# Second expert layer of experts 1, 2 and 4 as three fp32r products of high and low halves

**Profile.** One profiled execution on the slowest core, in us unless ns is written; L12 is line 12 of the kernel. 1 busy time (PEld: TensorE's weight loads), 2 busy tenths in 40 slices (PEclk: granted clock), 3 DMA queues, 4 the chain that ended last, 5 costly groups with the idle time before them and its releaser, 6 DMA issues.

```text
span 950.7 us, 23627 instructions
## 1 busy us (share of the span) xinstructions
PE 862.4 (91%) x6718; PEld 690.9 (73%) x6719; DVE 708.0 (74%) x2864; ACT 553.7 (58%) x1167; POOL 430.3 (45%) x430
## 2 busy tenths in 40 slices
PE   8998988889776699999999989899999999999998
PEld 7787877777665599999999989555555555555564
DVE  5888878888643599777777778888777777777763
ACT  4788877778633365665656654555544544554454
POOL 3256767767744715240010043555555565545310
PEclk9999999999975799999999999999999999999999
DMA  4511121113100566666565652333333333333322
GB/s 128 159 40 59 54 63 47 54 57 99 35 27 25 155 193 198 172 179 175 163 173 167 172 165 73 98 115 107 115 110 116 123 112 112 123 110 109 103 84 90
DMA packets 102415, 105.95 MB, mean 111 GB/s; under 512 B 27103, under 2 KB 86385, under 8 KB 100177
## 3 DMA queue, kind: packets, MB, share of 16 engines
q1 hardware_dynamic: 91808, 86.36, 30.3%
q0 software_dynamic: 8880, 18.19, 6.1%
q10 hardware_dynamic: 1664, 0.66, 0.2%
HBM read 79.94 MB, written 25.23 MB: 111 GB/s over the span
## 4 chain that ended last, share of the span: by engine, by line
PE 38%; issue 14%; POOL 8%; DVE 4%; another core or an unknown queue 2%; ACT 0%; POOLq 0%; DVEq 0%; ACTq 0%
PE banks L2240 15%; PE banks L2277 9%; POOL expert_rows L1546 5%; PE banks L2403 3%; PE banks L2395 3%; PE banks L2371 2%; PE banks L2252 2%; POOL xb_c L1556 1%; PE banks L2309 1%; POOL rs_c L1564 1%; DVE xn_c L1920 1%; DVE base_all L1929 0%; DVE st_d L1937 0%; PE banks L2298 0%
## 5 line engine op out<-in xcount | busy, mean ns | idle before, releaser
L1546 POOL DMA_INDIRECT expert_rows<-slots_out,slot_c x128 | 144.9, 1132 | 97.2 <-DVE ys L1790 67.0
L371 POOL DMA_INDIRECT slots_in<-flat,slot_now x120 | 120.3, 1002 | 39.1 <-issue 39.1
L2240 PE MATMUL banks<-xT_hi,w_hi 128*128 128x256 f32 (+1 forms) x426 | 125.7, 295 | 0.9 <-issue 0.9
L2240 PE MATMUL banks<-xT_hi,w_lo 128*128 128x256 f32 (+1 forms) x426 | 119.7, 281 | 0.0
L2240 PE MATMUL banks<-xT_lo,w_hi 128*128 128x256 f32 (+1 forms) x426 | 119.3, 280 | 0.0
L2277 PE MATMUL banks<-w_sb,prod 128*128 (+1 forms) x852 | 106.7, 274 | 0.4 <-DVE prod L1816 0.4
L2277 PEld LDWEIGHTS banks<-w_sb,prod 128*128 128x128 f32 (+1 forms) x852 | 101.0, 191 | 0.9 <-issue 0.6
L2240 PEld LDWEIGHTS banks<-xT_hi,w_hi 128*128 128x128 f32 (+1 forms) x426 | 75.1, 176 | 1.6 <-issue 1.6
L2240 PEld LDWEIGHTS banks<-xT_lo,w_hi 128*128 128x128 f32 (+1 forms) x426 | 75.4, 177 | 0.0
L2240 PEld LDWEIGHTS banks<-xT_hi,w_lo 128*128 128x128 f32 (+1 forms) x426 | 75.2, 176 | 0.0
L1611 ACT ACTIVATE w_hi<-w_raw 128x684 fp32r<-128x684 f32 x71 | 54.9, 773 | 31.5 <-PE banks L2240 24.2
(11 more groups left out here) (313 smaller groups left out, 2414.9 us busy)
## 6 DMA issues: line engine op xcount, KB each, us to landing
gate_bc<-gates_dram SPq DMA_DIRECT2D x16, 1536.0 KB
w_raw<-in_w SPq DMA_DIRECT2D x71, 342.0 KB
xs<-slots_in SPq DMA_DIRECT2D x71, 128.0 KB
slots_out<-ys SPq DMA_DIRECT2D x71, 128.0 KB
base_all<-in_x SPq DMA_DIRECT2D x16, 256.0 KB
out<-ob SPq DMA_DIRECT2D x16, 256.0 KB
slots_in<-zrow SPq DMA_DIRECT2D x20, 128.0 KB
adjt<-in_adj_t SPq DMA_DIRECT2D x32, 64.0 KB
```

The source lines that it names most:

```text
L371: G.indirect_dma_start(out=slots_in, out_offset=bass.IndirectOffsetOnAxis(ap=slot_now0[p][:, n:n + 1], axis=0), in_=flat[p][:, n // 2, :], ...
L1546: G.indirect_dma_start(out=rows[p][:, n, :], out_offset=None, in_=slots_out[0:filled(g) * R, :], in_offset=bass.IndirectOffsetOnAxis(ap=sl ...
L2240: last = T.matmul(banks[bank][0:m, half * R:(half + 1) * R], ww[:, par, n * HIDP + c * P:n * HIDP + c * P + m], xx[:, par, :], start=q == ...
```

**Timings so far.**

| quantity | value |
|---|---|
| device time, median of 3 (lowest to highest) | 959.17 us (958.35 to 964.08) |
| profiled execution, its own time | 952.56 us |
| profiled execution, span of the core | 950.7 us |
| mean granted TensorE clock, share of full speed | 0.959 |
| busy PE / PEld / DVE / ACT / POOL over the span | 91% / 73% / 74% / 58% / 45% |
| busy PE / DVE / ACT / POOL from 800 to 820 us | 18.26 / 14.89 / 10.20 / 12.89 us of 20 |
| fp32 products of the second layer (L2395), one pass 128x512 | 592 ns, with overlap |
| POOL addition 128x512 (L1556), mean | 1281 ns |
| ScalarE bias and ReLU 128x512 (L1637) | 0.67 to 0.69 us |

**Reference program.**

```python
def _L1_gnn_ref(x, adj, weight, bias):
    d_inv_sqrt = (jnp.sum(adj, axis=-1) + 1e-05) ** (-0.5)
    adj_norm = d_inv_sqrt[..., :, None] * adj * d_inv_sqrt[..., None, :]
    support = jnp.einsum('bni,io->bno', x, weight)
    return jnp.einsum('bnm,bmo->bno', adj_norm, support) + bias

def _L1_ffn_ref(features, router_w1, ..., expert_b3):
    rh = jax.nn.relu(features @ router_w1 + router_b1)
    expert_logits = jax.nn.softmax(rh @ router_w2 + router_b2, axis=-1)
    top_w, top_i = jax.lax.top_k(expert_logits, TOP_K)      # 2 of 6
    routing_weights = jax.nn.softmax(top_w, axis=-1)
    h1 = jax.nn.relu(jnp.einsum('bsd,edh->bseh', features, expert_w1) + expert_b1)
    h2 = jax.nn.relu(jnp.einsum('bseh,ehf->bsef', h1, expert_w2) + expert_b2)   # the layer that changes
    expert_out = jnp.einsum('bsef,efo->bseo', h2, expert_w3) + expert_b3
    sel = jnp.take_along_axis(expert_out, top_i[:, :, :, None], axis=2)
    return jnp.sum(sel * routing_weights[..., None], axis=2)

x = x + _L1_gnn_ref(_layernorm(x), adj, ...)
x = x + _L1_ffn_ref(_layernorm(x), ...)
```

**Patch.** The second-layer products of experts 1, 2 and 4 become three fp32r products each, high by high, high weights by low activations and low weights by high activations. POOL prepares the halves of those weights once. For each group ScalarE writes the high half of h1 straight from PSUM with a second activation, and the low half is the difference of h1 and its high half, computed by POOL for experts 2 and 1 and by VectorE for expert 4. ScalarE's `ra1` moves ahead of `gTc`, `ra4` moves ahead of `rb0`, and some waits on the reuse of the h1 tiles change. The tiles for the halves of h1 are those that held the halves of weights and tokens in the stage before.

```diff
--- before.py
+++ after.py
@@ -1257,6 +1257,8 @@
             rb1, rw2, rb2 = sb("rb1", [P, 1]), sb("rw2", [P, 8]), sb("rb2", [P, 8])
             ew1_hi, ew1_lo = sb("ew1_hi", [P, NE1 * C], f32r), sb("ew1_lo", [P, NE1 * C], f32r)
             ew2, ew3 = sb("ew2", [P, NE1 * C]), sb("ew3", [P, NE1 * C])
+            HALVED = (1, 2, 4)
+            ew2_hi, ew2_lo = sb("ew2_hi", [P, 3 * C], f32r), sb("ew2_lo", [P, 3 * C], f32r)
             eb1, eb2 = sb("eb1", [P, NE1]), sb("eb2", [P, NE1])
             eb3, eb3_hi, eb3_s = sb("eb3", [P, C]), sb("eb3_hi", [P, C], f32r), sb("eb3_s", [P, C], f32r)
             mhalf = sb("mhalf1", [P, NG * TG])
@@ -1292,6 +1294,8 @@
             rk, ohr, gate = sb("rk", [P, TG, 2]), sb("ohr_c", [P, TG, 2, 8]), sb("gate", [P, TG, 32])
             h1 = [w[:, 1, 0:2, :].rearrange("p c r -> p (c r)") for w in (act1, prod)] + [sb("h1_2", [P, GT])[:, :]]
             h2 = [f[:, :, :].rearrange("p t c -> p (t c)") for f in flat] + [act1[:, 0, 0:2, :].rearrange("p c r -> p (c r)")]
+            h1_hi, h1_lo = ([b[:, i, 0:GT] for b in (w_hi, w_lo) for i in range(2)][k::2] + [x[:, :, :].rearrange("p u r -> p (u r)")]
+                            for k, x in ((0, xT_hi), (1, xT_lo)))
             h2g = [xs[:, 0:2, :, :].rearrange("p u t c -> p (u t c)"), ys[:, :, :, :].rearrange("p u t c -> p (u t c)"),
                    prod[:, 0, 0:2, :].rearrange("p c r -> p (c r)")]
             oT = sb("oT", [P, GT])
@@ -1316,14 +1320,15 @@
                               "st1 mv1 var1 rstd1 f3 f3T hi lo rh rhr logits "
                               "etop ep gateT gTc eb oTc oT ob")
 
-            per = {n[0].rstrip("012345"): Steps(sem("per_" + n[0]), " ".join(n)) for n in (
+            per = {n[1].rstrip("012345"): Steps(sem("per_" + n[0]), " ".join(n)) for n in (
                 ("a4", "a2", "a1", "a0", "a3", "a5"),
-                ("ra2", "ra0", "ra1", "ra3", "ra4", "ra5"),
+                ("ra2", "ra0", "ra1", "ra4", "ra3", "ra5"),
                 ("b0", "b1", "b2", "b3", "b4", "b5"),
                 ("rb0", "rb1", "rb2", "rb4", "rb3", "rb5"),
-                ("m0", "m1", "m2", "m3", "m4", "m5"),
+                ("lo4", "m0", "m1", "m2", "m3", "m4", "m5"),
                 ("c0", "c1", "c2", "c3", "c4", "c5"))}
 
+            halved = Steps(sem("halved"), "lo2 lo1")
             router = Steps(sem("router"), "lg top dtop z zr pk dp topi e1 topf rk0 oh rk1 ohr gate ghi glo")
 
             def reused(engine, by, n, g):
@@ -1519,12 +1524,18 @@
                         pool.wait_ge(ld_w, 16 * NW)
                         for high, w in ((ew1_hi, ew1), (rw1_hi, rw1), (eb3_hi, eb3)):
                             G.tensor_copy(high[:, :], w[:, :]).then_inc(prepared, 1)
-                        pool.wait_ge(prepared, 4)
+                        ew2_halved = ew2[:, C:3 * C], ew2[:, 4 * C:5 * C]
+                        ew2_parts = [(ew2_hi[:, s], ew2_lo[:, s], w) for s, w in zip((slice(0, 2 * C), slice(2 * C, 3 * C)), ew2_halved)]
+                        for high, low, w in ew2_parts:
+                            G.tensor_copy(high, w).then_inc(prepared, 1)
+                        pool.wait_ge(prepared, 6)
+                        for high, low, w in ew2_parts:
+                            G.tensor_tensor(low, w, high.bitcast(f32), ALU.subtract).then_inc(prepared, 1)
                         for low, w, high in ((ew1_lo, ew1, ew1_hi), (rw1_lo, rw1, rw1_hi), (eb3_s, eb3, eb3_hi)):
                             G.tensor_tensor(low[:, :], w[:, :], high[:, :].bitcast(f32), ALU.subtract).then_inc(prepared, 1)
-                        pool.wait_ge(prepared, 7)
+                        pool.wait_ge(prepared, 11)
                         G.tensor_copy(eb3_s[0:16, :], eb3_hi[0:16, :].bitcast(f32)).then_inc(prepared, 1)
-                        pool.wait_ge(prepared, 8)
+                        pool.wait_ge(prepared, 12)
 
                     def gt(n, g, p):
 
@@ -1570,8 +1581,19 @@
                                 pool.wait_ge(at["f3"], g)
                             G.tensor_tensor(rs_b[:, :], var_b[:, :], mhalf[:, 0:TG], ALU.pow).then_inc(at["rstd1"], 1)
 
+                    def lo_of(n, g):
+
+                        if g is not None:
+                            i = HALVED.index(n)
+                            pool.wait_ge(per["ra"].sem, per["ra"].at(f"ra{n}", g))
+                            if has(g - 1):
+                                pool.wait_ge(per["b"].sem, per["b"].at(f"b{n}", g - 1))
+                            G.tensor_tensor(h1_lo[i], h1[n % 3][:, :], h1_hi[i].bitcast(f32), ALU.subtract).then_inc(halved.sem, 1)
+
                     def body(g, p):
                         gt(7, g[1], p[1])
+                        lo_of(2, g[3])
+                        lo_of(1, g[3])
                         if isinstance(g[0], int) and g[0] == 2:
                             for n in range(4):
                                 gt(n, 2, p[0])
@@ -1633,7 +1655,21 @@
 
                         if g is not None:
                             act.wait_ge(per["a"].sem, per["a"].at(f"a{n}", g))
-                            reused(act, "b", n, g)
+                            if n in (0, 3):
+                                reused(act, "b", n, g)
+                            elif n == 5:
+                                act.wait_ge(halved.sem, halved.at("lo2", g))
+                            elif n == 4:
+                                act.wait_ge(halved.sem, halved.at("lo1", g))
+                            elif has(g - 1):
+                                if n == 1:
+                                    act.wait_ge(per["m"].sem, per["m"].at("lo4", g - 1))
+                                else:
+                                    act.wait_ge(per["b"].sem, per["b"].at("b5", g - 1))
+                            if n in HALVED:
+                                if n != 2 and has(g - 1):
+                                    act.wait_ge(per["b"].sem, per["b"].at(f"b{n}", g - 1))
+                                S.activation(h1_hi[HALVED.index(n)], banks[B_A[n]][:, :], ACT.Relu, bias=eb1[:, n:n + 1])
                             S.activation(h1[n % 3][:, :], banks[B_A[n]][:, :], ACT.Relu, bias=eb1[:, n:n + 1]).then_inc(per["ra"].sem, 1)
 
                     def rb(n, g):
@@ -1701,14 +1737,14 @@
                         tT_(later(g[0], 1))
                         ra(0, g[1])
                         rb(5, g[2])
+                        ra(1, g[1])
                         gTc(g[1], p[1])
-                        ra(1, g[1])
+                        ra(4, g[1])
                         rb(0, g[1])
                         ra(3, g[1])
                         oTc(g[2])
                         rb(1, g[1])
                         hi(later(g[0], 1), p[0])
-                        ra(4, g[1])
                         ra(5, g[1])
                         rb(2, g[1])
                         rhr(g[0])
@@ -1721,7 +1757,7 @@
                     blocks(act, block_of, 1)
                     hi(0, 0)
                     S.preload_act_table(ACT.Exp)
-                    act.wait_ge(prepared, 8)
+                    act.wait_ge(prepared, 12)
                     sweep(act, body)
 
                 @block.vector
@@ -1980,6 +2016,15 @@
                             reused(dve, "c", n, g)
                             V.tensor_tensor(h2g[n % 3][:, :], h2[n % 3][:, :], gate_bc[p][:, n, :], ALU.mult).then_inc(per["m"].sem, 1)
 
+                    def lo_of(n, g):
+
+                        if g is not None:
+                            i = HALVED.index(n)
+                            dve.wait_ge(per["ra"].sem, per["ra"].at(f"ra{n}", g))
+                            if has(g - 1):
+                                dve.wait_ge(per["b"].sem, per["b"].at(f"b{n}", g - 1))
+                            V.tensor_tensor(h1_lo[i], h1[n % 3][:, :], h1_hi[i].bitcast(f32), ALU.subtract).then_inc(per["m"].sem, 1)
+
                     def lg_(g):
                         if g is not None:
                             dve.wait_ge(at["logits"], g + 1)
@@ -2102,6 +2147,7 @@
                         add0(later(g[1], 2), p[1])
                         f3_(later(g[2], 1))
                         add1(later(g[1], 2), p[1])
+                        lo_of(4, g[3])
                         ob_(g[4])
                         lo(later(g[2], 1), p[2])
                         st0(later(g[1], 2))
@@ -2174,7 +2220,7 @@
                         elif k == 15:
                             pick(1, 1)
                         elif k == LOOPED:
-                            dve.wait_ge(prepared, 8)
+                            dve.wait_ge(prepared, 12)
                             add0(0, 0)
                         elif k == LOOPED + 1:
                             add1(0, 0)
@@ -2221,7 +2267,7 @@
                     def first_group(t):
 
                         if t == 0:
-                            pe.wait_ge(prepared, 8)
```

(17 more changed lines are left out.)

**Estimate beforehand.** TensorE was taken to set most of each last-stage step, with a wait for ScalarE's copy of aT; the mean of -1.6 and +4.5 us, about +1.5 us, gave 961 us, range 951 to 971.

**Effect.** Change in run time: +1.9%.

The changed kernel takes 979.43 us (median of 10 runs) against 962.41 us for the kernel before in the same series; the ratio is 1.0186, 95% interval 1.0145 to 1.0226. It is slower by about 17 to 18 us; 961 us had been forecast, with a range from 951 to 971 us.

A forecast was written before the change was run, and what follows sets the result against it.

The forecast's parts named there:

- VectorE's added subtraction: Last stage: VectorE's one added subtraction should fit into its idle time.
- The sum of the work: Last stage: mean of -1.6 us if aT's copy follows TensorE and +4.5 us if it follows ep, about +1.5 us.
- the turn from one group to the next: Turn of a step: if aT's copy follows ep by a fixed time, ten middle steps each gain 0.45 us, +4.5 us.
- one half of the forecast: The case where aT's copy follows ep by a fixed time, +4.5 us; the other, following TensorE, gave -1.6 us.
- 0.70 us expected: TensorE, experts 1, 2 and 4: three fp32r products take about 0.70 us against 0.86 us, saving 0.16 us per expert.
- The transposes behind expert 1: TensorE behind expert 1: output transposes wait for their copy, so only some 0.1 of 0.16 us can come through.
- The wait for the features' low half: Behind experts 2 and 3 TensorE already stands 0.63 us for f_lo; a shorter expert 2 lengthens that wait.
- ScalarE's extra eviction: ScalarE, expert 2: the added 0.69 us eviction stands ahead of ep, so ep comes about 0.7 us later.
- the first layer of expert 0: Expert 0's first layer needs the bank expert 2's eviction reads, and starts perhaps 0.15 us later.
- POOL's subtraction for expert 1: POOL's two added subtractions, 1.28 us each by its addition of the same shape, should fit into idle time.
- The slow way out that was named: All of ep's delay reaches ten steps and TensorE's longer idle time lowers its clock: 10 x 1.2 us, near 971 us.

**Why the prediction was wrong.**

**The main cause was not in the forecast.** It priced the work that moved between the engines and the waits behind it. The step that failed is the one that let VectorE's added subtraction fit into idle time and cost nothing. The subtractions with their waits, in the loop and in the steps written out ahead of it, made VectorE's loop three instructions longer and let it begin five later. The change costs some 18 us because VectorE, with the loop in that place, stands still at each of its returns; the runs point to code that is fetched anew. At each of the loop's four returns VectorE stands twice, 2.5 to 4.1 us each, with nothing to wait for: 26.6 us in the trace of the changed kernel and none there in that of the kernel before. Moving that loop 24 instructions on, by memsets that compute nothing of use, brought the changed kernel from 979.43 to 952.59 us. Moving it by 8 did not (983.30 us), and only shifted the second standstill by 8 instructions. The kernel before, with its own loop moved by 12 and nothing of the change, rose by 2.1% to 985.70 us.

The packets of the instruction queue tell the same: 33 or 34 in every kernel without standstills, 53 to 55 in every one with them. The Trainium skill, page Runtime: NRT & Kernel Launch, section Instruction fetch mechanics, says that engines other than TensorE hold 512 instructions as two blocks of 256, and that a taken branch to a block outside of them waits for a fetch. By that rule the trace agrees: a boundary at the 11th of 268 instructions leaves 257 behind it, one more than a block, so the loop touches three blocks; before, a boundary at the 16th of 265 left 249, and the loop touched two. The trace alone puts the first boundary behind the 11th or the 12th instruction, and the 16th is worked out from the five instructions, so this count is an argument and not a measurement; that the place of the loop decides is shown by the three runs that moved it.

**The sum of the work was forecast as a loss of 1.5 us; it is a gain.** With the loop moved out of the way the changed kernel stands 1.6% below the kernel before (ratio 0.9843, 0.9716 to 0.9970), 3 to 27 us. A second step of the forecast failed here, the one on the turn from one group to the next: ScalarE's copy of aT, the graph layer's product with the adjacency, was taken in one half of the forecast to stay behind the router's exponential ep by a fixed 3.56 us, so that a later ep would cost ten steps 0.45 us each. With the loop in a good place the copy follows ep by 1.3 to 2.9 us at the turns from 640 to 900 us. The rows of ScalarE in the changed kernel with its loop moved by 24:

```profile
819.76 0.21 ACT L1717 ACTIVATE ep<-dp 128x4 f32<-128x4 f32 x1
821.34 0.60 ACT L1688 ACTIVATE tT_c<-banks 128x512 f32<-128x512 f32 x1 [1.37 <-PE banks L2354]
```

The gap is 1.37 us here, and the copy starts 0.13 us after the modelled end of aT's products. TensorE's idle time ahead of the products that need the copy falls with it, between 640 and 900 us, from 21.5 us at ten turns of the kernel before to 5.0 us at six turns, the longest 1.5 us, of the changed kernel with the loop moved. The line in the waits of the kernel before (line, reason, total, times, longest):

```profile
PE banks L2309 <- ACT tT_c L1651: 21.5, 10, 2.3
```

The stretch from 640 to 900 us of the kernel before and, below it, of the changed kernel with the loop moved (span, busy time of PE, PEld, DVE, ACT, POOL, granted clock, DMA share, GB/s):

```profile
640.00:900.00 260.00, 237.86 (x936) 141.32 (x935) 189.25 (x942) 130.18 (x228) 142.17 (x134) 0.95 0.33 109
```

```profile
640.00:900.00 260.00, 243.47 (x1038) 148.49 (x1037) 226.39 (x1019) 158.43 (x281) 190.96 (x168) 1.00 0.36 120
```

In the same 260 us the second does 11% more TensorE instructions, partly because three products stand for two passes; a step lasts 21.4 us there in the mean, from copy to copy, against 23.0 us before. The granted clock is 1.00, not 0.95: in the kernel before it was 0.50 of full speed (1.2 GHz) for 3.0 to 3.5 us shortly after eight of the ten pauses of 1.9 to 2.3 us. So some 8 us of the gain at most are what TensorE saves in the products (0.17 us for each of three in 16 steps), and the rest fits the shorter pause and the clock; that split was not measured by itself. Nor is it known why the long pause is there in the kernel before. An earlier load of the adjacency left it at 3.54 us.

**What held, and what was a little off.** One fp32 product costs TensorE 0.86 us and three fp32r products 0.69 us, against 0.70 us expected. The transposes behind expert 1 still wait for the copy they need, 0.49 us at their weight loads in one step of the changed kernel. The wait for the features' low half grew, as expected of a shorter expert 2: between 640 and 900 us it holds TensorE's weight loads for 0.95 us a step in the mean with the loop moved, against 0.57 us in the kernel before. ScalarE's extra eviction came ahead of ep as feared and held up the first layer of expert 0, where 0.15 us had been guessed: with the loop moved TensorE stood 0.27 to 0.77 us for it in each of twelve steps. POOL's subtraction for expert 1 took 1.48 us in the mean in the changed kernel where 1.28 us had been taken, and has 1% of the chain that ended last, so it does not lie wholly in idle time.

**The slow way out that was named** was ep's delay and a lower clock, 12 us over ten steps, near 971 us; ep's 0.7 us is 7 us of that, and the rest, for the clock, had no working behind it. It came in part. In four turns of the changed kernel, each at the end of a short step, the copy came 3.55 to 3.61 us behind ep and TensorE stood 2.2 us for it, and after two of these the clock was 0.50 for 3 to 3.5 us. But the kernel before had such pauses at ten turns, so they are not what made the changed kernel slower. The lowest clock, 0.83 over 20 us, came behind a standstill of VectorE.

**What to carry to other kernels.**

An edit to a rolled loop has a price that no work shows: a few instructions more in its body, or ahead of it, can shift it in the program so that the engine stops at each return. Count the instructions of a long loop (265 and 268 here), and look in the trace for idle time given as "issue" at the first instructions of the body and for more packets on the instruction queue. Before such a change is judged, move the loop by a dozen or two instructions and time it again: here the same change is 1.9% slower or 1.6% faster by that alone.

**What the runs showed of the hardware that was not expected.**

- One standstill, put down to a fetch of code, held VectorE for 2.0 to 5.0 us, and two came at each return: 24.9 to 26.6 us over four returns, in three kernels. The times lost against the same kernel with its loop placed well were 21 us (985.70 less 964.21, the kernel before) and 31 us (983.30 less 952.59, the changed one).
- A boundary in the code can be read off the trace to within an instruction or two: the second standstill moved by 8 instructions when the loop did.
- TensorE's granted clock was 0.50 of full speed (1.2 GHz) for 3.0 to 3.5 us after eight of the ten pauses of 1.9 to 2.3 us at the turns of the kernel before, 25 us in all, and stayed at 1.00 after the other two. In the changed kernel with its loop moved, whose longest pause at a turn was 1.5 us, it was 1.00 from 640 to 900 us.
